# Experts, layer norm, offset convolution, sampling and deformable convolution merged into one stage by chunks

## Time and profile before

| | |
|---|---|
| median of 3 runs | 8343.26 us (8342.1 to 8349.67) |
| profiled execution | 8349.34 us, span 8347.2 us |
| TensorE matmul busy | 5177.0 us, 62% of the span |
| VectorE, ScalarE, GpSimd busy | 49%, 27%, 44% |
| mean granted TensorE clock | 0.796 |
| DMA | 666.45 MB, mean 80 GB/s |

### The profile page before, as it was taken

One profiled execution on the slowest core, in us unless ns is written; L12 is line 12 of the kernel. 1 busy time (PEld: TensorE's weight loads), 2 busy tenths in 40 slices (PEclk: granted clock), 3 DMA queues, 4 the chain that ended last, 5 costly groups with the idle time before them and its releaser, 6 DMA issues. The chain is left out here.

```text
span 8347.2 us, 90861 instructions
## 1 busy us (share of the span) xinstructions
PE 5177.0 (62%) x29243; PEld 3810.0 (46%) x29243; DVE 4069.8 (49%) x5568; ACT 2215.7 (27%) x4377; POOL 3658.0 (44%) x3651
## 2 busy tenths in 40 slices
PE   6888877775365998758888888855134334500006
PEld 4444444443242444548888888843123223400006
DVE  4888877778742444345555555553022232211308
ACT  0666666663022333321111111121012112200000
POOL 2000000000022433227777777722677777777560
PEclk7899988887567999879999999976567666755558
DMA  3000000000007001616666666636122222211206
GB/s 136 37 2 6 6 6 6 6 1 0 41 26 238 28 27 49 197 50 191 192 193 192 191 193 191 193 93 54 22 50 65 46 46 58 63 24 18 21 9 227
DMA packets 371381, 666.45 MB, mean 80 GB/s; under 512 B 113722, under 2 KB 234086, under 8 KB 363142
## 3 DMA queue, kind: packets, MB, share of 16 engines
q0 software_dynamic: 167584, 375.46, 17.6%
q1 hardware_dynamic: 200886, 262.14, 10.5%
q10 hardware_dynamic: 2736, 26.74, 0.8%
HBM read 514.09 MB, written 200.21 MB: 86 GB/s over the span
## 5 line engine op out<-in xcount | busy, mean ns | idle before, releaser
L2052 POOL DMA_INDIRECT XN<-graph_sources,es_ibuf x1408 | 1392.2, 989 | 461.9 <-issue 461.9
L1431 POOL DMA_INDIRECT XN<-corner_table,dp_index x1296 | 1376.3, 1062 | 464.8 <-issue 389.4
L1450 PE MATMUL psum<-XN 128*128 128x128 f32 x10368 | 1297.6, 287 | 272.1 <-DMA XN<-corner_table,dp_index 271.5
L1450 PEld LDWEIGHTS psum<-XN 128*128 128x128 f32 x10368 | 1260.4, 203 | 295.0 <-issue 294.1
L1489 DVE TENSOR_TENSOR XN<-ident,dp_corner_w 128x512 f32<-128x512 f32 x1296 | 912.0, 704 | 871.1 <-PE psum L1450 852.9
L732 POOL TENSOR_TENSOR X<-X,at_att 128x384 f32<-128x384 f32 x48 | 117.8, 2454 | 1690.8 <-DVE at_att L907 1690.8
L1981 PE MATMUL psum<-ident,es_tops 128*20 128x128 f32 x11 | 4.2, 385 | 1189.1 <-DVEq L2143 1189.1
L623 PE MATMUL psum<-at_probs,at_hT 128*128 128x384 f32 x1728 | 704.8, 491 | 6.4 <-ACT at_probs L701 6.3
L587 PE MATMUL psum<-at_stack 128*128 128x384 bf16 x1728 | 422.6, 397 | 279.5 <-ACT psum L685 203.9
L1475 ACT ACTIVATE XN<-psum 128x384 f32<-128x384 f32 x432 | 212.2, 491 | 1428.3 <-PE psum L1450 1428.3
L1981 PEld LDWEIGHTS psum<-ident,es_tops 128*20 128x20 f32 x11 | 1.0, 94 | 1190.9 <-DVEq L2143 1190.9
(11 more groups left out here) (407 smaller groups left out, 8815.0 us busy)
## 6 DMA issues: line engine op xcount, KB each, us to landing
corner_table<-ln_rows SPq DMA_DIRECT2D x192, 192.0 KB, 2.8
expert_rows<-es_y SPq DMA_DIRECT2D x48, 768.0 KB, 3.8
XN<-expert_rows SPq DMA_DIRECT2D x48, 768.0 KB, 8.9
XN<-graph_sources,es_ibuf POOLq DMA_INDIRECT x1408
XN<-corner_table,dp_index POOLq DMA_INDIRECT x1296, 3.6
graph_states<-XN ACTq DMA_DIRECT2D x11, 1536.0 KB, 5.3
X<-in_x SPq DMA_DIRECT2D x8, 1152.0 KB, 14.2
xn_first<-XN SPq DMA_DIRECT2D x12, 768.0 KB, 3.2
```

The costliest lines, as they stand in the source:

```text
L1431: pool.indirect_dma_start(out=patches[:, b, k, :], out_offset=None, in_=table, in_offset=bass.IndirectOffsetOnAxis(ap=index[:, t, k:k + 1] ...
L1450: mm = nc.tensor.matmul(ps[:, g, (k % 3) * TILE:(k % 3 + 1) * TILE], patches[:, b, k, c * D:(c + 1) * D], diag[:, k % RING, c, :], start=c ...
L2052: pool.indirect_dma_start(out=G[:, b, f, :], out_offset=None, in_=t["sources"], in_offset=bass.IndirectOffsetOnAxis(ap=ibuf[:, b, f:f + 1] ...
```

```diff
+class Middle:
+    UNITS, BEATS, LAG = 8, 9, 12
+    SLOTS = CHUNKS + LAG
+    GROUPS = TILES * 3
+    RING = 6
+    TABLE_ROWS = 3
+    H, B, O, M0, M1, G, Y = 0, 2, 3, 4, 5, 6, 7
+def search_slot(j):
+    return j // 2 if j < 2 * 11 else 11 + (j - 22)
+def middle(core, pe0, pd, gates, xn_dram, x_dram, tables, zero, cleared_table, fs, keys):
...
+    group_of = lambda s, k: BEATS * (s - LAG) + k
...
         @block.sync
+            def load_xe(n):
+                if n >= 3:
+                    sp.wait_ge(h_mm, U * (n - 2))
+                    sp.wait_ge(x_half, n - 2)
+                sp.dma_start(xe[:, n % 3, :], xn_dram[:, chunk(n)]).then_inc(xe_in[n % 3], 16)
+            for n in range(3):
+                load_xe(n)
...
             for k in range(parts_of):
+                sp.dma_start(flat(cleared_table)[k * size:(k + 1) * size].rearrange("(p f) -> p f", p=128),
+                             flat(zero).rearrange("(p f) -> p f", p=128)).then_inc(ends_in, 16)
...
+            for s in range(M.SLOTS):
+                if 1 <= s < CHUNKS + 1:      # save X of chunk s-1 for the residual
...
+                if 2 <= s < CHUNKS + 2:      # four copies of the rows of chunk s-2
...
+                if 1 <= s and s + 2 < CHUNKS:
+                    load_xe(s + 2)
...
         @block.gpsimd
+            def gather_group(q):
+                t, g = divmod(q, 3)
+                img = t // TPI
+                if t % TPI == 0 and g == 0:
+                    pool.wait_ge(sampled, img + 1)
...
+                if q >= RING:
+                    pool.wait_ge(turn_mm, q - RING + 1)
+                for j in range(3):
+                    pool.indirect_dma_start(
+                        out=patches[:, q % RING, j, :], out_offset=None, in_=tables[img],
+                        in_offset=bass.IndirectOffsetOnAxis(
+                            ap=index[:, img % 2, t % TPI, 3 * g + j:3 * g + j + 1], axis=0)
+                        ).then_inc(patch_in[q % RING], 16)
+            for s in range(M.SLOTS):
+                for j in searches(s):
+                    search(j)
+                for k in range(BEATS):
+                    if group_of(s, k) >= 0:
+                        gather_group(group_of(s, k))
         @block.tensor
+            def turn_taps(q):
+                pe.wait_ge(mixed, q + 1)
+                if q >= 1:
+                    pe.wait_ge(turned, q)
+                for j in range(3):
+                    for row in range(2):
+                        tr = nc.tensor.matmul(ps[:, M.G, j * TILE:(j + 1) * TILE],
+                                              patches[:, q % RING, j, 2 * row * D:(2 * row + 1) * D], core.ident[:, :],
+                                              start=row == 0, stop=row == 1)
+                tr.then_inc(turn_mm, 1)
...
+            for s in range(M.SLOTS):
+                for k in range(BEATS):
+                    q = group_of(s, k)
+                    if q >= 0:
+                        turn_taps(q)
+                    if s < CHUNKS and k < U:
+                        unit(s, s, k)
+                    if q >= 0:
+                        convolve_taps(q)
+                    if s < CHUNKS and k >= 1:
+                        second(s, k - 1)
...
         @block.scalar
+            def weigh(q):
+                t, g = divmod(q, 3)
+                img = t // TPI
+                act.wait_ge(patch_in[q % RING], 48 * (q // RING + 1))
+                for j in range(3):
+                    for c in (1, 3):
+                        x = patches[:, q % RING, j, c * D:(c + 1) * D]
+                        ins = act.activation(x, x, ACT.Copy, scale=corner_w[:, img % 2, t % TPI, 3 * g + j, c:c + 1])
+                ins.then_inc(scaled, 1)
...
+                    if q >= 0:
+                        take_taps(q)
+                    if s < CHUNKS and k < U:
+                        hidden(s, k)
...
+                    if 0 <= q + 2 < M.GROUPS:
+                        weigh(q + 2)
         @block.vector
+            def mix(q):
...
+                dve.wait_ge(scaled, q + 1)
+                for j in range(3):
+                    for c in (0, 2):
+                        x = patches[:, q % RING, j, c * D:(c + 1) * D]
+                        ins = dve.scalar_tensor_tensor(
+                            out=x, in0=x, scalar=corner_w[:, img % 2, t % TPI, 3 * g + j, c:c + 1],
+                            in1=patches[:, q % RING, j, (c + 1) * D:(c + 2) * D], op0=ALU.mult, op1=ALU.add)
+                ins.then_inc(mixed, 1)
...
-            experts(...); normalise(core, "ln3", ...); offsets(...); sample_points(...); deform(...)
+            middle(core, experts, deform, gates, xn_dram, x_dram, corner_tables, tables["placed"][0:EDGES, :],
+                   tables["states"], fs, edges["keys"].rearrange("(r s) -> r s", s=RUN))
```

More of the change, by code:

```diff
@@ new lines, in _ @@
+            ends = [(c, lo, hi) for c, back in enumerate(CORNERS)
+                    for lo, hi in ((0, PAD - back), (PIX + PAD - back, PIX + PAD)) if hi > lo]
+            for table in tables:
+                for c, lo, hi in ends:
+                    sp.dma_start(table[lo:hi, c * D:(c + 1) * D], zeros[0:hi - lo, :]).then_inc(ends_in, 16)
+            for s in range(M.SLOTS):
+                if 1 <= s < CHUNKS + 1:
+                    m = s - 1
+                    sp.wait_ge(x_done, m + 1)
+                    sp.dma_start(x_dram[:, chunk(m)], X[:, chunk(m)]).then_inc(saved[m // CPI], 16)
+                if 2 <= s < CHUNKS + 2:
+                    m = s - 2
+                    sp.wait_ge(rows_out, m + 1)
+                    for c, back in enumerate(CORNERS):
+                        at = m % CPI * CHUNK + PAD - back
+                        sp.dma_start(tables[m // CPI][at:at + CHUNK, c * D:(c + 1) * D]
+                                     .rearrange("(t p) c -> p t c", p=TILE), rows[:, m % M.TABLE_ROWS, :, :]
+                                     ).then_inc(stored[m % M.TABLE_ROWS], 16)
+                if 1 <= s and s + 2 < CHUNKS:
+                    load_xe(s + 2)
@@ L1023, in _ @@
+            sp.wait_ge(w_in, 16 * 12)
+            sp.wait_ge(ends_in, 16 * (parts_of + IMAGES * len(ends)))
+            for i in range(IMAGES):
+                sp.wait_ge(saved[i], 16 * CPI)
+            for k in range(M.TABLE_ROWS):
+                sp.wait_ge(stored[k], 16 * 4 * CHUNKS // M.TABLE_ROWS)
         @block.gpsimd
@@ L1035, in _ @@
[L1035 to L1052, removed]
-                                            in_offset=bass.IndirectOffsetOnAxis(ap=fs.iblk[:, at:at + 1], axis=0)
-                                            ).then_inc(rows_in[n % 2], 16)
+            pool.memset(sum_up[:, :], 0.0).then_inc(made, 1)
@@ new lines, in _, with search @@
+            pool.memset(padded[:, :, :], 0.0).then_inc(made, 1)
+            pool.wait_ge(made, MADE - 2)
+            pool.iota(small[:, 0:TPI], pattern=[[TILE, TPI]], base=0, channel_multiplier=1).then_inc(made, 1)
+            pool.iota(small[:, TPI:], pattern=[[SIDE, SIDE - 1]], base=SIDE, channel_multiplier=0).then_inc(made, 1)
+            def search(j):
+                if j >= 2:
+                    pool.wait_ge(searched, j - 1)
+                for k in range(SEARCH[j]):
+                    at = SEARCH_AT[j] + k
+                    pool.indirect_dma_start(out=fs.rows[:, j % 2, k, :], out_offset=None, in_=keys,
+                                            in_offset=bass.IndirectOffsetOnAxis(ap=fs.iblk[:, at:at + 1], axis=0)
+                                            ).then_inc(found[j % 2], 16)
@@ L1062, in transpose_gates @@
                 pe.wait_ge(gt_done, n + 1)
-                pe.wait_ge(gT_out, n + 1)
+                if n >= 2:
+                    pe.wait_ge(xc_done, n - 1)
                 for t in range(TPC):
-                    tr = nc.tensor.transpose(ps[:, BANK_T, t * TILE:(t + 1) * TILE], gt[:, b, t, :],
-                                             core.ident[:, :])
[L1067 to L1097, removed]
@@ new lines, in second, with mean @@
+            def second(n, u):
+                if u == 0 and n >= 1:
+                    pe.wait_ge(x_done, n)
+                pe.wait_ge(hg_done, n * U + u + 1)
+                nc.tensor.matmul(ps[:, M.O, 0:CHUNK], w2[:, u, :], hg[:, u % 2, :],
+                                 start=u == 0, stop=u == U - 1).then_inc(w2_mm, 1)
+                if u == 1:
+                    nc.tensor.matmul(ps[:, M.O, 0:CHUNK], b2[:, :], gT[:, n % 2, :], start=False, stop=False)
+            def mean(m):
+                pe.wait_ge(x_done, m + 1)
+                if m >= 1:
+                    pe.wait_ge(xn_done, m)
+                nc.tensor.matmul(ps[:, M.M0, 0:CHUNK], core.mean_w[:, :], X[:, chunk(m)],
+                                 start=True, stop=True).then_inc(mean_mm, 1)
@@ new lines, in variance, with spread @@
+            def variance(m):
+                pe.wait_ge(sq_done, m + 1)
```

(196 more changed lines are left out.)

601 lines of the change are left out of this document (208 added, 393 removed).

## The result

The changed kernel takes 7666.71 us (median; 7653.85 to 7677.99) against 8343.66 us measured beside it: 0.9187 of the time, 95% interval 0.9177 to 0.9197, or 677 us less. The predicted value was 7770 us, with a range of 7580 to 7960 us.

The account below looks back on a forecast made before the run. All engines nearly full, GpSimd's issues at 42.6 us of a 46 us full slot; 370 + 36 x 46 + 12 x 37 = 2470 us for 2978 gives 7840 us, 7560 without stall and 42 us slots; 7770 taken, range 7580 to 7960 us.

Parts of the forecast that it names:

- the experts, norm, offsets and sampling would hide behind the gathers: Merged stage: about 1176 us of mostly TensorE work can be hidden behind the gathers; no gathers or searches are removed.
- 1.33 us an issue: GpSimd in a full slot: each of 27 gathers and 5 searches takes about 1.33 us.
- GpSimd's 32 issues in it, 42.6 us: Full slot: 27 gathers and 5 searches, 32 times about 1.33 us, occupy GpSimd for 42.6 us.
- 3.4 us of waits inside the beats: Full slot: waits inside each beat raise the slot from GpSimd's 42.6 us to 46 us.
- TensorE's 38 us: TensorE in a full slot: 13.5 us experts, 5.6 us norm and offsets, 19.3 us deformable part with half the corner matmuls.
- ScalarE's 34 us and table loads: ScalarE in a full slot: 14 us old work plus 54 new scalings of at most 368 ns, 34 us, and some table loads.
- 37 us a slot: Last 12 slots: they hold gathers alone and take about 37 us each.
- 370 us on the first 12 slots: Slots before gathers: some 18 us each, plus experts stalled for most of some 210 us of DRAM table clearing in SyncE's queue.
- The strongest way to be slower: TensorE's short waits drop its clock from 0.95 to 0.5: 72 us a slot, kernel about 8770 us; slower by over 0.2%: 0.06.
- The total of 2470 us: Stretch from experts to last gather: 370 + 36 x 46 + 12 x 37 = 2470 us, for 2978 us now.

## Why the prediction was right in direction and size, and where its reasons failed

**The main cause: overlap.** The forecast that the experts, norm, offsets and sampling would hide behind the gathers of the deformable stage was right. With the same merged stage, but the deformable part held back until all the rest was done, the kernel took 8207.02 us instead of 7666.71: 540 of the 677 us are overlap. The rest is the new bilinear sum: put alone into the kernel before, it gave 8214.89 us, 124 us less than the 8339.07 us beside it. 540 + 124 = 664 us, nearly all of the gain. The two aren't independent. The 540 us were measured with the new sum in place, and no run merged the stages with the old one; in the kernel before TensorE was busy for 647 + 269 + 1574 = 2490 us in these stages, more than the 2330 us that all of them take now, so by this estimate the old sum would have left less to gain.

**Quicker gathers were not foreseen.** The forecast took 1.33 us an issue, gathers and searches together, with a gather at the 1.36 us of before. The merged stage shows 969 ns and some 0.3 us of issue, 1.27 us. The trace of before shows the cause: a gather that started at least 0.05 us into one of VectorE's instructions of 128x512 (0.69 us each) was longer by what was left of it, less some 0.12 us; 456 of the 1296 were so, by 0.32 us in the mean, and those that found VectorE idle took 0.95 us. The new sum has VectorE instructions half as long (346 ns instead of 704), so less is ever left to wait for; the longest gather in the kernel with the new sum alone took 1114 ns, before 1467. The Trainium skill, "SBUF — State Buffer", section "SBUF: two separate sides", says that VectorE and GpSimd share a port pair as an exclusive lock, which a VectorE instruction with two SBUF inputs takes against a GpSimd instruction that reads SBUF, and that whichever starts first keeps it for its whole instruction. The trace agrees that the gather waits for the rest of the instruction, but the new instructions have two SBUF inputs as well and cost only some 20 ns in the mean. It doesn't agree on the whole instruction: a VectorE instruction that starts 0.28 us into a gather takes its usual 0.69 us, and here the measurement decides.

**A full slot was taken too long, and its waits were added where they run beside.** A full slot is one in which experts and gathers both run. The sum took GpSimd's 32 issues in it, 42.6 us, as a floor and put 3.4 us of waits inside the beats on top, 46 us. The mean slot measured 1530/36 = 42.5 us: most take 40.7 us, and every sixth, with an image's sample points in it, 47.6 us. The floor was near: 32 issues at 1.27 us are 40.6 us, and in a plain slot GpSimd has next to no idle time. But it doesn't hold the slot alone: with a third of the gathers taken away the 36 full slots still took 1530 us, and a plain one 40.7 us. Beside it stands a limit of the same length, in part at least the exchange inside a beat: TensorE transposes, ScalarE copies, TensorE multiplies, and each waits for the other. So these waits are no addition to GpSimd's time. TensorE's 38 us were right (1355/36 = 37.6), ScalarE's 34 us and table loads nearly (1151/36 = 32.0; its new scalings last 390 ns and not at most 368, but follow each other every 0.31 us). Multiplying one beat later, with a third of the gathers gone, brought the mean slot from 42.3 to 40.9 us and that kernel from 7601.13 to 7544.4 us. That is 1.4 us of the nearly 5 us above TensorE's 37.6; what holds the rest was not isolated. TensorE's remaining waits were 71 us for VectorE, which waits for ScalarE, and 67 us for ScalarE to take a finished tile, a wait that the edit itself brought. With all gathers issued the edit was not run.

**At the end GpSimd is the floor.** In the last 12 slots, with no experts left, the forecast was 37 us a slot and 34 us were measured, about 27 issues at 1.27 us; with a third of the gathers gone these slots took 28 us each.

**The clearing of the DRAM table: right size, wrong mechanism.** The forecast put 370 us on the first 12 slots: 18 us a slot, and some 150 us for a stall of expert inputs queued behind 50 MB of clearing. 388 us were measured, but that it came so near is in part luck. A slot without gathers takes 20.5 us, not 18, TensorE idles for 99 us in the stall, and without the clearing this stretch is 118 us shorter. The inputs didn't wait as transfers in a queue: SyncE itself was held, 168 us for the issue of 56 small stores, and the load of the fourth chunk's input was issued only after them. With the clearing issued by ScalarE SyncE was held all the same, 147 us at one load, and the kernel took 7695.11 us. The Trainium skill, "DMA: Bandwidth & Descriptors", section "Issuing engines are not separate DMA queues", says that transfers of all issuing engines run on the same 16 DMA engines; the run agrees. But that run doesn't separate this cleanly, since ScalarE started the clearing ahead of the loads of the weights. Moved to the full slots in six transfers, the clearing let the first gather start 118 us earlier and made the full slots 110 us longer: the kernel took 7643.27 us, some 23 us less, with intervals that touch. The six slots that held a transfer took 56 to 61 us instead of 40.7. So moved in this way the stall was hardly a loss; whether smaller pieces would find spare transfer time in the full slots is open.

**The clock did not fall.** The strongest way to be slower was a clock at 0.5 through many short waits. The granted clock in the full slots was 0.98, against 0.95 in the old deformable stage.

**The size.** The terms of the sum were 370, 36 x 46 and 12 x 37 us; measured 388, 1530 and 412. The total of 2470 us was 140 us too high, 126 of it in the full slots: issues sized at 1.33 us instead of 1.27, and waits added that run beside them. Another 29 us of the gain lie outside the stretch that the sum covers. The 7770 us given lay 103 us above the measured time, inside the range.

## What to carry to other kernels

Where one stage is bound by an engine that merely issues gathers and its neighbours by TensorE, interleaving them by chunks gives back most of the shorter part; measure it by moving the lag until the overlap is gone, not by summing what the stages lost. An engine that is 95% occupied need not be the only limit: take some of its work away and look whether the slot shrinks. If it doesn't, a second limit of the same length stands beside it, and a gain needs both to fall. Before moving a large transfer out of a stall, look slot by slot at what it costs in the place that it goes to, and try it in pieces that fit the spare transfer time.

## What the runs showed of the hardware that was not expected

- In the kernel before, a gather of GpSimd is lengthened if it starts 0.05 us or more into a VectorE instruction of 0.69 us, by the rest of that instruction less about 0.12 us (1.43 us instead of 0.95 with 0.61 us left). One that starts 0.03 us after VectorE isn't (0.95 us), and VectorE then takes 0.75 us instead of 0.69. A VectorE instruction that starts later within the gather doesn't touch it (0.95 us at 4500.69, with VectorE starting at 4500.97).
- The issue of 56 small stores took 168 us on SyncE while 50 MB were being moved, and 24 us when they were not; one small load held it for 147 us.
- ScalarE's scaling of 128x128 by a value per partition lasts 390 ns, but six in a row take 1.86 us, 0.31 us each: durations of short instructions overlap.
